# A decoder layer with routed experts: the results of a token's four experts laid side by side in DRAM

## The edit

Row 4 * token + k of y now holds result k of a token: the row numbers that travel with the tokens are formed in that order, and a load of a group is one piece of 8 KB for each partition. The buffer in SBUF has the same order (tile, k, features), so each operand of the sums is two pieces of 1 KB at a distance of 4 KB.

```diff
--- before.py
+++ after.py
@@ -286,7 +286,7 @@
         hbT = [sb(f"hbT{u}", [P, P]) for u in range(2)]
 
         hs_sb = sb("hs_sb", [P, nseq, DK, S])
-        f4 = [w_flat[:, u * TOPK * FT * D:(u + 1) * TOPK * FT * D].rearrange("p (k t d) -> p k t d", k=TOPK, t=FT)
+        f4 = [w_flat[:, u * TOPK * FT * D:(u + 1) * TOPK * FT * D].rearrange("p (t k d) -> p t k d", k=TOPK, t=FT)
               for u in range(STEPS)]
         fst = [sb(f"fst{u}", [P, FT, 6]) for u in range(STEPS)]
         fag = [sb(f"fag{u}", [P, FT, 2]) for u in range(STEPS)]
@@ -632,15 +632,12 @@
 
         OUTS = [(j, min(FT, TILES - 1 - j)) for j in range(0, TILES - 1, FT)] + [(TILES - 1, 1)]
 
-        def flat(a):
-            return a.rearrange("p t d -> p (t d)")
-
         def part(g, k):
 
-            return flat(f4[g % STEPS][:, k, 0:OUTS[g][1], :])
+            return f4[g % STEPS][:, 0:OUTS[g][1], k, :]
 
         def sum_rows(g):
-            return bank[g % 8][:, 0:OUTS[g][1] * D]
+            return bank[g % 8][:, 0:OUTS[g][1] * D].rearrange("p (t d) -> p t d", d=D)
 
         def sync_out(e):
             for a in range(YS):
@@ -648,8 +645,8 @@
             for g, (j, n) in enumerate(OUTS):
                 u = g % STEPS
                 after(e, SEM[f"st_out{u}"], 16 * (g // STEPS))
-                e.dma_start(f4[u][:, :, 0:n, :],
-                            y[0:TOPK * N, :].rearrange("(k p j) d -> p k j d", k=TOPK, p=P)[:, :, j:j + n, :])\
+                e.dma_start(f4[u][:, 0:n, :, :].rearrange("p t k d -> p (t k d)"),
+                            y[0:TOPK * N, :].rearrange("(p j) d -> p (j d)", p=P)[:, j * TOPK * D:(j + n) * TOPK * D])\
                     .then_inc(SEM[f"ld_f{u}"], 16)
 
         def pe_out(e):
@@ -658,7 +655,7 @@
                 j, n = OUTS[g]
                 for t in range(n):
                     for k in range(DK):
-                        e.matmul(sum_rows(g)[:, t * D:(t + 1) * D],
+                        e.matmul(sum_rows(g)[:, t, :],
                                  hs_sb[:, (j + t) // T, k, (j + t) % T * P:(j + t) % T * P + P],
                                  w_shared_out[:, k, :], start=t == 0 and k == 0, stop=False)
 
@@ -689,7 +686,7 @@
                 e.tensor_tensor(part(g, 3), sum_rows(g), part(g, 3), ALU.add).then_inc(SEM["v_sum"], 1)
                 e.wait_ge(SEM["v_sum"], g + 1)
                 for t in range(n):
-                    m = e.bn_stats(fst[u][:, t, :], f4[u][:, 3, t, :])
+                    m = e.bn_stats(fst[u][:, t, :], f4[u][:, t, 3, :])
                 ch(m)
                 for t in range(n):
                     m = e.bn_aggr(fag[u][:, t, :], fst[u][:, t, :])
@@ -719,11 +716,11 @@
                 u = g % STEPS
                 e.wait_ge(SEM["v_nmr"], g + 1)
                 for t in range(n):
-                    m = e.activation(f4[u][:, 0, t, :], f4[u][:, 3, t, :], ACT.Identity, scale=frs[u][:, t:t + 1],
+                    m = e.activation(f4[u][:, t, 0, :], f4[u][:, t, 3, :], ACT.Identity, scale=frs[u][:, t:t + 1],
                                      bias=fnmr[u][:, t:t + 1])
                 m.then_inc(SEM["a_norm"], 1)
                 e.wait_ge(SEM["a_norm"], g + 1)
-                e.dma_start(out[j * P:(j + n) * P, :].rearrange("(t p) d -> p t d", p=P), f4[u][:, 0, 0:n, :])\
+                e.dma_start(out[j * P:(j + n) * P, :].rearrange("(t p) d -> p t d", p=P), f4[u][:, 0:n, 0, :])\
                     .then_inc(SEM[f"st_out{u}"], 16)
             for u in range(STEPS):
                 e.wait_ge(SEM[f"st_out{u}"], 16 * ((len(OUTS) - 1 - u) // STEPS + 1))
@@ -1183,7 +1180,8 @@
             after(e, SEM[f"st_rowb{i % 2}"], 16 * TOPK * (i // 2))
             e.wait_ge(SEM["a_row"], i + 1)
             e.tensor_scalar(idx[i % 2][:, :, :], slot[:, :, 0:TOPK], -1.0, None, ALU.add)
-            e.tensor_scalar(row[i % 2][:, :, :, D + 1].bitcast(I32), row[i % 2][:, :, :, D + 1].bitcast(I32), float(2 * T), None,
+            e.tensor_scalar(row[i % 2][:, :, :, D + 1].bitcast(I32), row[i % 2][:, :, :, D + 1].bitcast(I32),
+                            float(2 * T * TOPK), None,
                             ALU.add)
             e.tensor_reduce(row[i % 2][:, :, :, D].rearrange("p k t -> p t k"), mine[:, :, :, :], AX.X, ALU.add)\
                 .then_inc(SEM["v_key"], 1)
@@ -1303,7 +1301,7 @@
                 if t == 0:
                     e.wait_ge(SEM["g_iota"], 1)
                     for u in range(2):
-                        m = e.tensor_scalar(row[u][:, :, :, D + 1].bitcast(I32), dest_id[:, :, :], float(u * T), None,
+                        m = e.tensor_scalar(row[u][:, :, :, D + 1].bitcast(I32), dest_id[:, :, :], float(u * T * TOPK), None,
                                             ALU.add)
                     ch(m)
                     e.wait_ge(SEM["ld_const"], 16 * 5)
@@ -1389,7 +1387,8 @@
 
         @blk.gpsimd
         def _(e):
-            e.iota(dest_id[:, :, :], [[N, TOPK], [1, T]], base=-2 * T, channel_multiplier=TILES).then_inc(SEM["g_iota"], 1)
+            e.iota(dest_id[:, :, :], [[1, TOPK], [TOPK, T]], base=-2 * T * TOPK,
+                   channel_multiplier=TILES * TOPK).then_inc(SEM["g_iota"], 1)
             e.wait_ge(SEM["v_setup"], 4)
             for t in range(nseq + 6):
                 if live(t - 6):
```

## What the kernel has to compute

```python
topk_idx, topk_w = _route(tokens, router_weight, router_bias)      # four experts of 32 for a token
...
# mixed: for each token the sum of its four experts' results, each times its topk_w
        return mixed + shared
...
    x = _layernorm(x + _L0_attn_ref(x, ...), axis=-1)
    x = _layernorm(x + _L0_xattn_ref(x, ctx_1024, ctx_1024, ...), axis=-1)
    x = _layernorm(x + _L0_ffn_ref(x, ...), axis=-1)
```

## Baseline

| | |
|---|---|
| time, median of 3 | 793.93 us |
| profiled execution: its own time | 795.5 us |
| profiled execution: its span | 793.6 us |
| granted TensorE clock, mean | 0.974 |
| TensorE busy | 742.6 us (94%) |
| VectorE busy | 564.5 us (71%) |
| ScalarE busy | 476.0 us (60%) |
| end-stage loads, 15 of 1024 KB | 16.2 us from issue to landing, median |

### One profiled run, no edit

One profiled execution on the slowest core, in us unless ns is written; L12 is line 12 of the kernel. 1 busy time (PEld: TensorE's weight loads), 2 busy tenths in 40 slices (PEclk: granted clock), 3 DMA queues, 4 the chain that ended last, 5 costly groups with the idle time before them and its releaser, 6 DMA issues.

```text
span 793.6 us, 21763 instructions
## 1 busy us (share of the span) xinstructions
PE 742.6 (94%) x8276; PEld 627.1 (79%) x8276; DVE 564.5 (71%) x2038; ACT 476.0 (60%) x1110; POOL 349.8 (44%) x418
## 2 busy tenths in 40 slices
PE   9899899999999999999988764999999999999896
PEld 7778778888888888888876643888888888888454
DVE  4356578888888888888898864566666566654586
ACT  2667666777677767776675330666666666663133
POOL 0112203633563356335534753455555555554232
PEclk9999999999999999999999965999999999999999
DMA  7521122433343434343213423788898888763996
GB/s 257 158 100 58 65 98 88 133 122 115 136 136 120 132 117 126 123 124 133 82 51 106 141 103 120 248 273 262 280 301 277 274 271 266 246 222 102 391 402 236
DMA packets 75884, 138.84 MB, mean 175 GB/s; under 512 B 10882, under 2 KB 42114, under 8 KB 75651
## 3 DMA queue, kind: packets, MB, share of 16 engines
q1 hardware_dynamic: 58546, 97.97, 39.0%
q0 software_dynamic: 12864, 35.28, 11.9%
q10 hardware_dynamic: 4368, 4.20, 1.5%
HBM read 89.53 MB, written 47.87 MB: 173 GB/s over the span
## 4 chain that ended last, share of the span: by engine, by line
PE 82%; DVE 7%; DMA 5%; issue 2%; SPq 2%; ACT 2%; POOL 1%; ACTq 0%; DVEq 0%
PE banks L604 13%; PE banks L339 11%; PE banks L624 7%; PE banks L412 4%; PE banks L444 4%; PE banks L547 3%; PE banks L389 3%; PE banks L435 3%; PE banks L380 3%; PE banks L425 3%; PE banks L556 3%; PE banks L521 3%; PE banks L397 3%; DMA w_expert_tile<-y 2%; PE banks L513 2%; PE banks L487 2%
## 5 line engine op out<-in xcount | busy, mean ns | idle before, releaser
L1409 POOL DMA_INDIRECT y<-yb_tile,idcol_tile x140 | 134.2, 959 | 106.5 <-DVE yb_tile L1257 99.1
L604 PE MATMUL banks<-xbT_tile,wgu_tile 128*128 128x128 f32 x1024 | 136.6, 277 | 0.0
L604 PEld LDWEIGHTS banks<-xbT_tile,wgu_tile 128*128 128x128 f32 x1024 | 125.7, 193 | 0.4 <-ACT xbT_tile L809 0.3
L1257 DVE SCALAR_TENSOR_TENSOR yb_tile<-banks,rowsb_tile 128x256 f32<-128x256 f32 x140 | 67.7, 484 | 80.6 <-PE banks L624 52.7
L948 ACT ACTIVATE wgu_tile<-w_expert_tile 128x512 f32 x128 | 79.8, 623 | 24.2 <-DVE tab_i_tile L1232 17.3
L1387 POOL DMA_INDIRECT routed<-row_tile,idx_tile x64 | 62.5, 977 | 67.3 <-PE banks L457 51.8
L624 PE MATMUL banks<-w_expert_tile,hb_tile 128*128 x256 | 78.4, 388 | 0.7 <-DVE hb_tile L1244 0.6
L936 ACT ACTIVATE gb_tile<-banks 128x128 f32<-128x128 f32 x140 | 38.8, 277 | 63.5 <-PE banks L604 57.0
L1381 POOL DMA_INDIRECT routed<-row_tile,idx_tile x64 | 61.6, 963 | 33.8 <-issue 18.5
L1362 POOL TENSOR_TENSOR rs_tile<-ve_tile,half_neg_tile 128x2 f32<-128x2 f32 x16 | 11.1, 693 | 143.5 <-DVE ve_tile L1051 143.5
L809 ACT ACTIVATE xbT_tile<-banks 128x256 f32<-128x256 f32 x140 | 52.9, 378 | 9.3 <-PE banks L339 7.3
(11 more groups left out here) (242 smaller groups left out, 1818.4 us busy)
## 6 DMA issues: line engine op xcount, KB each, us to landing
w_early_tile<-w_expert SPq DMA_DIRECT2D x48, 384.0 KB
rowsb_tile<-routed SPq DMA_DIRECT2D x128, 129.0 KB
w_expert_tile<-y SPq DMA_DIRECT2D x15, 1024.0 KB, 16.2
w_expert_tile<-w_expert SPq DMA_DIRECT2D x16, 768.0 KB, 4.8
cT_tile<-ctxT SPq DMA_DIRECT2D x16, 384.0 KB, 3.2
routed<-zrow_tile SPq DMA_DIRECT2D x16, 258.0 KB, 3.9
xT_tile<-xT SPq DMA_DIRECT2D x16, 256.0 KB, 3.0
x_sb_tile<-x SPq DMA_DIRECT2D x16, 256.0 KB, 3.2
```

The source lines that it names most:

```text
L604: m = e.matmul(o[:, h * P:(h + 1) * P], wgu[s % WG][:, k * D + h * EI:k * D + (h + 1) * EI], xbT[s % 2][:, k * P:(k + 1) * P], start=k == ...
L1257: e.scalar_tensor_tensor(yb[s % YS][:, :], bank[6 + s % 2][:, 0:D], rowsb[s % ROWS][:, D:D + 1], rowsb[s % ROWS][:, 0:D], ALU.mult, ALU.ad ...
L1409: e.indirect_dma_start(y, bass.IndirectOffsetOnAxis(ap=idcol[n % ROWS][:, :], axis=0), yb[n % YS][:, :], None).then_inc(SEM[f"st_y{n % YS} ...
```

## On the chip

New time over old: 0.9955, so close to no change.

| | before | after |
|---|---|---|
| time, median of 22 runs each | 796.4 us | 792.11 us |
| ratio after / before | | 0.9955, 95% interval 0.9943 to 0.9968 |
| profiled execution: its time; its span | 795.5; 793.6 us | 791.21; 789.3 us |
| first issue of an end-stage load | 730.42 us | 729.75 us |
| TensorE's eighth sum begins | 757.68 us | 753.54 us |

The kernel before measured 793.93 us in its first three runs and 796.4 us as the median of 22, so the ratio, not the difference to the first number, tells the gain: 0.45% of 796.4 us, 3.6 us (2.5 to 4.5). The two profiles have the same: 3.47 us less between the first issue and the eighth sum, 0.1 us in the tail, and 0.67 us in the stages before. The last is no more than one profile differs from another: in second profiles the end stage began at 728.24 us before and 727.32 us changed.

A forecast was written before the change was run, and what follows sets the result against it. The prediction took DMA loads to bound the end stage up to the eighth load, then TensorE. Its one gain, 1.3 us from faster loads, gave 793.9 - 1.3 = 792.6 us, range 790.9 to 794.8.

The forecast's parts named there:

- Where the limit is: End stage, last 60 us: DMA loads of y limit until 757.64 us, then TensorE to 783.95; earlier stages and tail unchanged.
- The bound of 4.1 us: TensorE's idle time between 746 and 758 us in the end stage, claimed as all that faster loads can give.
- The rate: End-stage loads up to the eighth: 8 KB pieces lift the stream from 400 towards 435 GB/s, 0 to 2.0 us, taken 1.3.
- The way to the slower side: End-stage loads: pieces 128 KB apart in DRAM, 340 GB/s, eighth load 4.3 us later, about 798 us; slower by over 0.5% 0.07.
- Faster by over 0.5%: Whole kernel: chance 0.06, since it would take all of TensorE's idle 4.1 us in the end stage.

## Afterwards

### Why the prediction was right, and where its sum was short

The forecast was 792.6 us (790.9 to 794.8), a gain of 1.3 us, 0.16%. The median was 792.11 us, inside, but the kernel before had moved from 793.93 to 796.4 us over 22 runs. By the ratio of 0.9955 the gain was 3.6 us (2.5 to 4.5). Side and mechanism were right; the size was short by a factor of 2.7. That the forecast time lay only 0.5 us from the measured one is luck: the kernel before measured 2.5 us more than the sum began with, and the gain was 2.3 us larger.

**The main cause.** In the end stage the four results of a token are read back by 17 loads, and TensorE waits for the first eight. In pieces of 8 KB instead of 2 KB those eight are there 3.4 us earlier: from the first issue to TensorE's eighth sum it is 23.8 and 23.7 us in two profiles, against 27.3 and 26.9 before. What follows takes the same time, 35.8 against 35.9 us. With the new order of rows kept but pieces of 2 KB it was 26.5 and 26.6 us, so 2.8 of the 3.4 us come with the pieces (26.57 less 23.74 us, the means).

**Where the limit is: right.** The forecast said that DMA is the limit up to the eighth load and TensorE behind it, that the tail stays and that the stages before don't change. All three showed. Of loads behind the eighth nothing was gained: TensorE was full from 758 us on in both kernels.

**The bound of 4.1 us: held, but read too low.** It was the idle time of TensorE between 746 and 758 us. A group's sum shows as 1.98 us of busy time where it starts behind a wait, and as 1.72 us where nothing is waited for, so part of the waiting is booked as busy. From the first sum to the eighth there were in the kernel before 757.68 - 740.20 = 17.48 us for seven groups of 1.72 us, so 5.4 us of waiting; in the changed kernel 753.54 - 739.53 = 14.01 us, so 2.0 of it are left.

**The rate: right mechanism, size 1.3 us, measured about 1.8.** The forecast took a part of what lies between 400 and 435 GB/s, 0 to 2.0 us of 24.6 us. It took the issue at 733.05 us for the first; that was the fifth, the first was at 730.42 us, so that the stretch was 27.2 us long and the upper end would have been 2.2 us. The 400 came from a later stretch with stores among the loads; the stretch that counts, without them, ran at 388 GB/s and went to 424. With the stores held back until the eighth load a load took 2.71 us in the kernel before and 2.49 us in the changed one (756.86 less 754.37 us, its seventh and eighth sum), and eight times the difference is 1.8 us. Over pieces of 1, 2, 4 and 8 KB the stream ran at 349, 387, 410 and 424 GB/s, which is 9.5 to 10.2 ns for each piece and 37.4 ns for each KB on one of the 16 engines. Issuing was not the limit: with pieces of 1 KB 344 packets a microsecond went out, with 2 KB 194.

**Missed: the stores lose their share, 1.0 us.** Where both queues have work, the DMA engines serve one load packet and one store packet by turns (305 to 304 in 6 us of the changed kernel, 197 to 195 in 1.5 us of the kernel before). With loads of 8 KB and stores of 1 KB the stores get about a ninth of the bytes, where with 2 KB they got a third. They landed after 10.7 us instead of 6.2 (medians), and only 0.13 MB instead of 0.62 MB of them went between the first issue and the eighth sum. With the stores held back in both kernels the two were 25.9 and 23.5 us, 2.4 us apart and not 3.4, each with one profile.

**Missed: the start, about 0.5 us.** In both profiles of the kernel before the stream had 254 to 270 GB/s in its third microsecond and 340 in its fourth. With the new order of rows and pieces of 2 KB as before it had 381 to 399 and 403 to 410 there. The two are 27.1 and 26.6 us at the eighth sum. Why the old order is slower at the start is open: its loads read four regions 4 MB apart, and the scattered stores just before them wrote other places too. 1.8, 1.0 and 0.5 us are 3.3 of the 3.4 us.

**The way to the slower side: did not come.** A distance of 128 KB between the pieces in DRAM was to be feared at 340 GB/s; the stream ran at 424.

**A chance badly set.** Faster by over 0.5% had 0.06, "as it would take all of the idle 4.1 us"; with 3.6 us measured, and an interval that reaches 0.57%, that was too sure, as all three terms left out or sized low lay on the same side.

### What to carry to other kernels

Price a change of DMA pieces by the piece: here about 10 ns each on one engine, on top of 37.4 ns a KB, so that 2 KB to 8 KB is worth 9% of a saturated stream, 4 KB half to two thirds of that, and only as far as the loads end a wait. Then look at what else is queued at the same engines: a queue with larger packets takes a larger share, which helps if its transfers are waited for and hurts if a buffer waits for the others. Where a load waits for a buffer's store to land, give the result a buffer of its own: with GpSimd already taking over sums, that took the stage from 57.9 to 56.4 us (one profile each).

### What the runs showed of the hardware

- Where both queues had work waiting, the DMA engines took one packet of each by turns, though a load packet had eight times the bytes of a store packet: 305 packets of loads (2.24 MB) and 304 of stores (0.29 MB) in 6 us, and in 0.348 us 16 of each on 16 engines, with the same starts again 0.348 us later. A store of 256 KB took 10.7 us to land beside them in the median, and 16.01 us in the chain of one version.
- The read stream over four regions 4 MB apart had 254 and 270 GB/s in its third microsecond and 406 in its fifth (two profiles); the other orders, over one region or two, had 358 to 451 in their third. Behind that the rates with pieces of 2 KB were equal (388 and 387 GB/s). Where the rows had been written just before differed too, so the reads are not shown to be the cause.
- Adding on GpSimd, 128x512 f32, took 1.27 us in the median, and VectorE's sums beside it kept their 0.69 us.
